# Two layers of cross-attention: score products in 64-row tiles of TensorE's array, query tiles without zero padding

### What is the reference?

```python
def layer(x, context):
    h1 = ln(x, n1);  x = attn(h1, h1, q1, k1, v1, o1) + x
    h2 = ln(x, n2);  x = attn(h2, context, q2, k2, v2, o2) + x
    h3 = ln(x, n3)
    a, g = split(h3 @ ff_w1 + ff_b1)
    return (a * gelu(g)) @ ff_w2 + ff_b2 + x

def attn(x, ctx, wq, wk, wv, wo):      # per head, dh = 16
    sim = einsum('bhid,bhjd->bhij', x @ wq, ctx @ wk) * dh ** -0.5
    return (softmax(sim) @ (ctx @ wv)) @ wo + bo
```

### What does the change do?

Both products of the scores and those for the maxima contract only the partitions of their own head (50 or 48 of them, at partition 0 or 64). The queries lose the plane per head of a pair: `QS` is half as large, is no longer set to zero, and the scratch in DRAM has no rows of zeros. Units are issued in pairs (heads e = 0, 1 in adjoining products), each waiting for its own bank. The scores wait for both their banks before the first product, and their order is now by pair p, then e. Three constants of the planner change; the rest of the program (fills, weighing, exponentials, reductions) keeps its code.

```diff
-SCORES, WEIGH, UNIT, REDUCE, EXPONENTIALS = 0.44, 0.27, 0.00, 0.49, 0.94
+SCORES, WEIGH, UNIT, REDUCE, EXPONENTIALS = 0.20, 0.27, 0.00, 0.49, 0.94
-OPEN_LENGTH, MOST_UNITS = 1.6, 3
+OPEN_LENGTH, MOST_UNITS = 1.6, 4
...
-                slot.units.append((q.n, unit_at[q.n]))
-                unit_at[q.n] += 1
-                pe, dve = pe + UNIT, dve + REDUCE
+                slot.units += [(q.n, unit_at[q.n]), (q.n, unit_at[q.n] + 1)]
+                unit_at[q.n] += 2
+                pe, dve = pe + UNIT, dve + 2 * REDUCE
...
-        QS = sb("QS", [P, QUERY_SLOTS, 2, HG // 2, TQ], F32R)
+        QS = sb("QS", [P, QUERY_SLOTS, HG // 2, TQ], F32R)
...
-        def score_rows(q, h, n0, cols):
-            return KS[:, h // 2, q.at + n0:q.at + n0 + cols], QS[:, q.slot, h % 2, h // 2, :]
+        def score_rows(q, h, n0, cols, rows):
+
+            own = slice(ROWS * (h % 2), ROWS * (h % 2) + rows)
+            return KS[own, h // 2, q.at + n0:q.at + n0 + cols], QS[own, q.slot, h // 2, :]
...
-            sp.wait_ge(queries_zero, 2)
-            zeros = QS[0:SCORE - DATA, 0, 0, 0, :].bitcast(F32).rearrange("r (o n) -> r o n", o=1)
-            for s in ("q1", "q2"):
-                for i in range(N):
-                    sp.dma_start(scr[s, i][:, DATA:SCORE, :].rearrange("h r n -> r h n"),
-                                 zeros.to_broadcast([SCORE - DATA, H, TQ])).then_inc(scratch_zero, 16)
...
-            v.memset(QS[:, :, :, :, :].bitcast(F32), 0.0).then_inc(queries_zero, 1)
...
-            def unit(no):
+            def unit_pair(no):
+
                 n, u = UNIT_ORDER[no]
                 q = GROUPS[n]
                 c, t, h = q.units[u]
                 first, last = q.parts[c]
...
-                gone = owner_gone("unit", no)
-                if gone:
-                    pe.wait_ge(*gone)
-                keys, queries = score_rows(q, h, first, last - first)
-                mm(pd[no % PD][:, 0:last - first], queries[:, t * P:(t + 1) * P], keys, start=True, stop=True
-                   ).then_inc(unit_ready, 1)
+                for e in range(2):
+                    gone = owner_gone("unit", no + e)
+                    if gone:
+                        pe.wait_ge(*gone)
+                    keys, queries = score_rows(q, h + e, first, last - first, DATA)
+                    mm(pd[(no + e) % PD][:, 0:last - first], queries[:, t * P:(t + 1) * P], keys, start=True, stop=True
+                       ).then_inc(unit_ready, 1)
 
             def scores(s):
                 q, k = STEP[s]
                 m = q.rows[k]
...
-                for e in range(2):
-                    job = 2 * s + e
-                    if job >= PR:
-                        pe.wait_ge(score_free, job - PR + 1)
-                    for p in range(2):
-                        keys, queries = score_rows(q, 2 * p + e, k * P, m)
+                if 2 * s + 1 >= PR:
+                    pe.wait_ge(score_free, 2 * s + 1 - PR + 1)
+                for p in range(2):
+                    for e in range(2):
+                        job = 2 * s + e
+                        keys, queries = score_rows(q, 2 * p + e, k * P, m, SCORE)
                         ins = mm(pr[job % PR][0:m, p * TQ:(p + 1) * TQ], keys, queries, start=True, stop=True)
-                    ins.then_inc(score_ready, 1)
+                        if p:
+                            ins.then_inc(score_ready, 1)
```

More of the change, by code:

```diff
@@ L548, in blocks_kernel @@
         banks = [pf] + pd
-        scr = {(s, i): nc.dram_tensor(f"scr_{s}_{i}", (H, SCORE, TQ), F32, kind="Internal").ap()
+        scr = {(s, i): nc.dram_tensor(f"scr_{s}_{i}", (H, DATA, TQ), F32, kind="Internal").ap()
                for s in ("q1", "q2") for i in range(N)}
@@ L559, in blocks_kernel @@
         identr_set = sem("identr_set")
-        queries_zero = sem("queries_zero")
-        scratch_zero = sem("scratch_zero")
+        maxima_zero = sem("maxima_zero")
         key_ones = sem("key_ones")
@@ L636, in scratch @@
             return scr[s, layer(s, i) if s[0] == "k" else i]
-        def score_rows(q, h, n0, cols):
-            return KS[:, h // 2, q.at + n0:q.at + n0 + cols], QS[:, q.slot, h % 2, h // 2, :]
+        def score_rows(q, h, n0, cols, rows):
+            own = slice(ROWS * (h % 2), ROWS * (h % 2) + rows)
+            return KS[own, h // 2, q.at + n0:q.at + n0 + cols], QS[own, q.slot, h // 2, :]
         def own_queries(q, e, first, last):
-            return QS[ROWS * e + first:ROWS * e + last, q.slot, e, :, :]
+            return QS[ROWS * e + first:ROWS * e + last, q.slot, :, :]
         def values(q, k, m, h):
@@ L733, in stage_group @@
                     sp.wait_ge(*stored_by(p))
-                if part < 0 and q.n == 0:
-                    sp.wait_ge(scratch_zero, 16 * 2 * N)
                 heads = scratch(splits_for(q, part)[0])[q.g * HG:q.g * HG + HG].rearrange("(p e) r n -> p e r n", e=2)
@@ L739, in stage_group @@
                     if part < 0:
-                        sp.dma_start(own_queries(q, e, 0, SCORE).bitcast(F32), heads[:, e, :, :].rearrange("p r n -> r p n")
+                        sp.dma_start(own_queries(q, e, 0, DATA).bitcast(F32), heads[:, e, :, :].rearrange("p r n -> r p n")
                                      ).then_inc(queries_in[q.slot], 16)
@@ L814, in _ @@
             for e in range(2):
-                sp.dma_start(KS[ROWS * e + DATA:ROWS * e + ROWS, :, :].bitcast(F32),
-                             V["C"][0:ROWS - DATA, 0:columns].rearrange("r (o n) -> r o n", o=1).to_broadcast([ROWS - DATA, 2, columns])
+                sp.dma_start(KS[ROWS * e + DATA:ROWS * e + SCORE, :, :].bitcast(F32),
+                             V["C"][0:SCORE - DATA, 0:columns].rearrange("r (o n) -> r o n", o=1).to_broadcast([SCORE - DATA, 2, columns])
                              ).then_inc(key_ones, 16)
-            sp.wait_ge(queries_zero, 2)
-            zeros = QS[0:SCORE - DATA, 0, 0, 0, :].bitcast(F32).rearrange("r (o n) -> r o n", o=1)
-            for s in ("q1", "q2"):
-                for i in range(N):
-                    sp.dma_start(scr[s, i][:, DATA:SCORE, :].rearrange("h r n -> r h n"),
-                                 zeros.to_broadcast([SCORE - DATA, H, TQ])).then_inc(scratch_zero, 16)
             load_weights("kv2", 0)
@@ L1031, in _ @@
             v = nc.vector
-            v.memset(MS_flat[:, :].bitcast(F32), 0.0).then_inc(queries_zero, 1)
-            v.memset(QS[:, :, :, :, :].bitcast(F32), 0.0).then_inc(queries_zero, 1)
+            v.memset(MS_flat[:, :].bitcast(F32), 0.0).then_inc(maxima_zero, 1)
             dve.wait_ge(consts, CONSTS)
@@ L1127, in minus_maxima @@
                 dve.wait_ge(max_steps, MAX_STEPS * q.n + 1)
+                if q.n == 0:
+                    dve.wait_ge(maxima_zero, 1)
                 by_head = nm[:, :, :].rearrange("q t (p e) -> q e p t", e=2)
@@ L1258, in unit @@
                 first, last = q.parts[c]
-                if no == 0:
-                    pe.wait_ge(key_ones, 32)
                 if u == 0:
@@ L1274, in scores @@
                 m = q.rows[k]
+                if s == 0:
+                    pe.wait_ge(key_ones, 32)
                 if k == 0:
                     pe.wait_ge(max_in[q.n % 2], 32 * (q.n // 2 + 1))
-                for e in range(2):
-                    job = 2 * s + e
-                    if job >= PR:
-                        pe.wait_ge(score_free, job - PR + 1)
-                    for p in range(2):
-                        keys, queries = score_rows(q, 2 * p + e, k * P, m)
+                if 2 * s + 1 >= PR:
[4 more added lines that the diff above has]
+                        keys, queries = score_rows(q, 2 * p + e, k * P, m, SCORE)
                         ins = mm(pr[job % PR][0:m, p * TQ:(p + 1) * TQ], keys, queries, start=True, stop=True)
-                    ins.then_inc(score_ready, 1)
+                        if p:
+                            ins.then_inc(score_ready, 1)
             def weigh(s):
@@ L1309, in _ @@
                     scores(slot.step)
-                for _ in slot.units:
-                    unit(no)
-                    no += 1
+                for _ in range(len(slot.units) // 2):
+                    unit_pair(no)
+                    no += 2
                 for place in slot.places:
```

### What did one profiled run look like?

One profiled execution on the slowest core, in us unless ns is written; L12 is line 12 of the kernel. 1 busy time (PEld: TensorE's weight loads), 2 busy tenths in 40 slices (PEclk: granted clock), 3 DMA queues, 4 the chain that ended last, 5 costly groups with the idle time before them and its releaser, 6 DMA issues.

```text
span 866.6 us, 13940 instructions; the slowest of 8 cores (844.4 to 866.6 us)
## 1 busy us (share of the span) xinstructions
PE 777.8 (90%) x4956; PEld 486.0 (56%) x4956; DVE 481.2 (56%) x1029; ACT 383.3 (44%) x750; POOL 128.7 (15%) x192
## 2 busy tenths in 40 slices
PE   4588799978999999989899978998997999997898
PEld 2245466546555556557675546765563556553775
DVE  4056587366877888775662241128744988843101
ACT  2105455602657676555645722123641166674210
POOL 5001111201112222231112211011110000001100
PEclk9869899998999999999899996999998699998558
DMA  9556553371657665557462147456525022202340
GB/s 195 149 152 193 168 145 76 98 183 37 178 151 197 181 173 150 142 169 227 141 182 73 46 128 224 145 175 190 114 56 140 2 72 65 62 13 76 94 134 16
DMA packets 85113, 110.74 MB, mean 128 GB/s; under 512 B 11677, under 2 KB 73790, under 8 KB 84470
## 3 DMA queue, kind: packets, MB, share of 16 engines
q1 hardware_dynamic: 83126, 109.59, 46.1%
q0 software_dynamic: 1920, 0.26, 0.2%
HBM read 69.12 MB, written 35.81 MB: 121 GB/s over the span
## 4 chain that ended last, share of the span: by engine, by line
PE 72%; DVE 10%; SPq 7%; DMA 6%; issue 2%; ACT 2%; POOL 1%; DVEq 0%; POOLq 0%; ACTq 0%
PE pr L1283 17%; PE po L1302 15%; PE pd L1269 12%; PE pd L1238 4%; DVE mxC L1120 4%; PE pf L1190 3%; DMA QS<-scr_q 3%; PE pf L1238 3%; PE pf L1209 2%; PE pf L1217 2%; PE pd L1249 2%; PE pf L1249 2%; SPq L822 2%; PE pd L1242 1%; DVE mxS L1120 1%
## 5 line engine op out<-in xcount | busy, mean ns | idle before, releaser
L1005 ACT ACTIVATE ET<-pr 128x512 f32<-128x512 f32 (+1 forms) x510 | 276.9, 595 | 170.6 <-PE pr L1283 164.5
L1120 DVE TENSOR_REDUCE mxC<-pd 128x1 f32<-128x400 f32 (+1 forms) x480 | 244.3, 565 | 72.2 <-PE pd L1269 71.7
L1269 PE MATMUL pd<-KS,QS 128*128 128x400 f32 (+2 forms) x600 | 181.2, 402 | 42.1 <-DMA QS<-scr_q 22.9
L1283 PEld LDWEIGHTS pr<-QS,KS 128*128 128x128 f32 (+1 forms) x1020 | 136.7, 187 | 106.1 <-ACT ET L1005 62.0
L1283 PE MATMUL pr<-QS,KS 128*128 128x256 f32 (+1 forms) x1020 | 190.1, 308 | 0.4 <-ACT ET L1005 0.4
L1302 PE MATMUL po<-ET,V 128*32 128x256 f32 (+1 forms) x2040 | 164.2, 395 | 0.1
L1269 PEld LDWEIGHTS pd<-KS,QS 128*128 128x128 f32 x600 | 107.9, 202 | 72.4 <-issue 27.5
L1120 DVE TENSOR_REDUCE mxS<-pd 128x1 f32<-128x512 f32 x120 | 75.2, 677 | 32.3 <-PE pd L1269 31.7
L899 POOL DMA_DIRECT2D QS<-MT x60 | 33.5, 559 | 296.1 <-DVE MT L1138 296.1
L1302 PEld LDWEIGHTS po<-ET,V 128*32 128x32 f32 (+1 forms) x2040 | 40.0, 107 | 63.3 <-ACT ET L1005 27.7
L887 POOL TENSOR_TENSOR room<-raw,room 128x384 fp32r<-128x384 f32 x40 | 40.3, 1009 | 162.3 <-ACT room L938 154.7
(11 more groups left out here) (104 smaller groups left out, 690.2 us busy)
## 6 DMA issues: line engine op xcount, KB each, us to landing
room<-parts SPq DMA_DIRECT2D x60, 320.0 KB, 3.5
KS<-scr_k SPq DMA_DIRECT2D x90, 150.0 KB, 3.2
parts<-room SPq DMA_DIRECT2D x40, 256.0 KB, 2.4
raw<-ff_w_dram SPq DMA_DIRECT2D x40, 192.0 KB, 3.4
QS<-scr_q SPq DMA_DIRECT2D x60, 100.0 KB
scr_k<-split SPq DMA_DIRECT2D x12, 400.0 KB
scr_q<-split SPq DMA_DIRECT2D x36, 128.0 KB
KS<-scr_k SPq DMA_DIRECT2D x30, 150.8 KB, 3.1
```

The source lines that it names most:

```text
L1005: activation(ET[0:q.rows[k], s % 2, e, :], pr[job % PR][0:q.rows[k], :], ACT.Exp).then_inc(score_free, 1)
L1120: v.reduce_max(mx[q.kind][:, t, h, c:c + 1], pd[no % PD][:, 0:last - first], AX_X).then_inc(unit_free, 1)
L1269: mm(pd[no % PD][:, 0:last - first], queries[:, t * P:(t + 1) * P], keys, start=True, stop=True).then_inc(unit_ready, 1)
L1283: ins = mm(pr[job % PR][0:m, p * TQ:(p + 1) * TQ], keys, queries, start=True, stop=True)
```

### How long did it take before?

| | us |
|---|---|
| time, median of 2 runs | 875.93 (872.44 to 879.42) |
| the profiled execution | 868.42, the span of its slowest core 866.6 |
| TensorE busy | 777.8 (90% of the span) |
| VectorE busy | 481.2 (56%) |
| ScalarE busy | 383.3 (44%) |
| GpSimd busy | 128.7 (15%) |
| mean granted TensorE clock of that core | 0.915 of full speed |

### What did the forecast say?

The prediction took TensorE to bound the kernel where the change acts. Gains of 39 us (maxima and scores together), 38 us (scores with few maxima) and some 8 us elsewhere gave 875.9 - 85 = 791 us, range 745 to 838.

### Did it help?

| | before | changed |
|---|---|---|
| time, median | 868.09 us (857.15 to 936.1, 10 runs) | 1153.82 us (1133.22 to 1165.12, 11 runs) |
| profiled execution | 868.42 us | 1150.86 us |
| mean granted clock, lowest to highest of the cores | 0.915 to 0.951 | 0.618 to 0.700 |
| TensorE busy | 777.8 us (90%) | 1028.7 us (90%) |
| VectorE busy | 481.2 us | 475.4 us |

A forecast was written before the change was run, and what follows sets the result against it.

The forecast's parts named there:

- the pairs overlap: Score products and products for the maxima: two heads in two row tiles run at once, each pair costing about one product.
- the column tiles of the weighing: Evidence for overlap: the weighing's four heads in four 32-column tiles, matmuls of 395 ns each, yet 80 ns each of busy time.
- 371 us become about 185 us: TensorE time of the score products (190.1 us) and those for the maxima (181.2) with pairs overlapping; not all reaches the end.
- may spoil part of it: Risk to the gain, without a size: TensorE idle more often, and with it a lower granted clock.
- forecast gain of 85 us: Whole run: 39 us where maxima and scores run together, 38 where scores run with few maxima, some 8 elsewhere.
- the two waits of a pair coming due together: Second risk to the gain, in the paired products, named without a size.
- the way to the other side: Row tiles don't overlap, and scores waiting for both banks lose some 0.1 us in 255 steps: about 901 us; slower, chance 0.03.
- the floors: VectorE, taken as 43.5 of 50 us, where maxima and scores run together; ScalarE's exponentials, 1.09 us per step, with few maxima.

### Why was the prediction wrong?

791 us (745 to 838) were forecast, with a chance of 0.03 for slower by over 2%; it became 1153.82.

**The main cause is TensorE's clock.** With the 64-row tiles its mean grant fell from 0.92 to 0.95 of full speed to 0.62 to 0.70, and where scores and maxima run together it stood at 1.2 of 2.4 GHz. Row tiles on the old plan, with the new order and waits of the scores, took 1037.12 us against 865.85: 171 us slower, at a clock of 0.65 to 0.70. The weighing of the values, which the change leaves alone, rose from 164.2 to 253.2 us of TensorE.

**The second cause is the plan.** It puts four products for the maxima into a slot, for three banks, and TensorE waits for VectorE before the fourth, with the weighing behind it. The new plan, order and waits with full 128-row products at full clock took 969.08 us, 103 us over before; put on top of the tiles, the new plan and the rest of the change cost 117 us (1037.12 to 1153.82). The 171 and the 103 are not two separate parts of the 286 us that were lost, as both runs have the new order and waits of the scores.

**Right: the pairs overlap.** The prediction had two row tiles cost about one product, by the column tiles of the weighing. At full clock four score products now pass in 0.34 us instead of 0.58, where exactly half would be 0.29. The Trainium skill, "TensorE: Matmul & The Clock Gate", section "Part 3: Packing small matmuls — row/col tiling", has small products at different tile positions run concurrently in the array; the trace agrees.

**Wrong: "371 us become about 185 us".** The scores took 189.1 us of TensorE (190.1 before) and the products for the maxima 242.1 (181.2 before). The overlap is in there; half the clock took it back.

**Wrong: the clock as something that "may spoil part of it".** That was the step that failed. A lower granted clock was named as a risk and given no price, while it lies on every product, fill and weighing. Worse, the reason behind it (TensorE idle more often) is only the small part of it: TensorE was busy 90% of the span before and after the change, and 93% with the tiles on the old plan. With full-tile products and half of them left out, so that TensorE had about the lighter load of overlapping pairs, the clock was 0.86 to 0.90, and the time 867.05 us. That itself would have undone the forecast gain of 85 us: at 867 the kernel is where it was. The tiles cost another 170 us beyond it, with about the same durations of each phase of a step. After a wait of 1.6 to 1.8 us both kernels fell to half clock; with TensorE busy all of the time from there, the full-tile one was back at full clock after 8 us, the one with tiles stayed at half clock for 83 us and came back only when full-tile products of the output projection stood beside its own. So in these two kernels a product in a 64-row tile counts for less in bringing the clock back than the same time in the full tile. It isn't the number of rows: with half of the products on 66 of 128 rows, still in the full tile, the kernel took 877.19 us at 0.90 to 0.93.

**Wrong: steps kept their form.** The prediction named "the two waits of a pair coming due together" as a risk, again without a price, and did not reckon with the raised limit of products in a slot. Against the number of banks it was a new wait: steps of 2.53 us with four products and 1.37 with none, at full clock, against 1.78 with three and 1.23 with none. The 0.14 us on the steps with none go with the wait for both score banks ahead of the first product, as the trace has TensorE's weight load wait there for the exponentials, 0.54 us against 0.41 before; that part was not tried alone.

**Wrong: the way to the other side.** "The two row tiles don't overlap" at 901 us was neither what happened nor the size of it. The rival to price was half clock in the dense stretches: eight products of the weighing take 1.08 us there instead of 0.64, on a TensorE that is busy 90% of the span.

**Not tested: the floors.** The forecast stopped at VectorE's and ScalarE's work, and VectorE had only 24.8 of 50 us in the dense stretch from 400 us on, so neither floor was reached. One reading was too broad as well: VectorE's 41 to 42 of 50 us were taken for all of 200 to 400 us, where the kernel before has 35.0 to 41.2.

What stays open: why a product in a 64-row tile counts for less. Short gaps between products lower the clock too: full-tile products that each wait for the end of the last gave 1480.43 us at 0.62 to 0.73. Products alternating between a 64-row and the full tile left such gaps (four scores 0.77 us instead of 0.58, 1323.29 us in all), so there the two can't be told apart. Nor do tiles lose the clock everywhere: on the old plan they kept full clock for 12 us of steps with tiles alone, until the next wait, and the weighing took 1.08 us until 131 us and 0.64 from 139 us on, where products of the context's projection (96 rows) stand in the same slots. In the dense stretches later the clock was 0.50 to 0.61. How much full-tile work is needed beside them stays open; a full-tile product added to the changed kernel in each of the 255 steps only cost 150 us, and it also added a change of tile shape to each.

### What carries over to other kernels?

Before work is taken off an engine that is busy 90% of the time, ask what its clock will do: price the stretch once at half clock, by the durations that the trace has at 1.2 GHz, and set that against the gain. Row tiles may be worth trying where full-tile work stands beside them and brings the clock back after a wait; a single run with the tiles alone, on the old schedule, shows it. Hold every limit in a planner against the number of buffers behind it: with three banks the fourth product waits for a reader, and whatever stands behind it in the queue waits too.

### What did the runs show of the hardware that was not expected?

- The busy share doesn't tell the clock. With row tiles TensorE was busy 10.00 of 10.00 us and stayed at 0.50; with full tiles and nearly the same durations it went back to full clock 8 us after a wait. The Trainium skill, "TensorE: Matmul & The Clock Gate", section "What's actually happening", has the clock set by how busy TensorE has been recently. With the profile's busy time for "busy" that doesn't hold here: the measurement decides.
- The granted clock can read 1.00 in the first part of a trace where the durations say otherwise. With the tiles on the old plan the window from 100 to 150 us says 1.00, but the weighing there is at half clock at first; so the mean clock given above for that kernel is, if anything, too high. Its timeline:

```profile
122.47 3.05 PE L1210 MATMUL pf<-cT,w_kv 96*128 96x402 f32 x4
125.44 1.08 PE L1304 MATMUL po<-ET,V 128*32 128x256 f32 x8
...
139.46 0.64 PE L1304 MATMUL po<-ET,V 128*32 128x256 f32 x8
```

- Padding cost no time that a run shows, and filling the full tile took part in keeping the clock: leaving out zeros down to 66 rows in half of the products gained nothing (877.19 us against 865.85), and leaving them out down to 50 rows, in 64-row tiles, brought the clock from 0.92 to 0.95 down to 0.65 to 0.70.
- Alternating between a 64-row and the full tile costs time at full clock: 0.77 us for four score products, two of them in either tile, against 0.58 with all four in the full tile. Alternating between 66 and 128 rows, both in the full tile, took 0.58 too.
- Half of the score and maxima work left out, in the full tile and on the old plan, gained next to nothing (867.05 us against 865.68): the clock was 0.86 to 0.90 instead of 0.92 to 0.95, and the waits for VectorE and ScalarE were 14 us longer.
